# Weight parts stored in one piece, low halves split earlier, relative logits copied into the band's own space

### What does this kernel compute?

```python
def ffn(x):                                   # 8 experts, the best 2 weighted, plus a shared one
    scores = softmax(xt @ gate_w.T); topk_w, topk_i = top_k(scores, 2)
    for e in range(8):
        y = y + comb[:, e:e + 1] * (silu(xt @ w1[e]) * (xt @ w3[e]) @ w2[e])
    return y + silu(x @ sw1) * (x @ sw3) @ sw2
def attn(x):                                  # 16 heads of 8, 512 positions
    logits = einsum('bhqd,bhkd->bhqk', q, k) / sqrt(8)
    pos = rel_pos_logits(q, rel_emb)          # q . rel_emb[key - query], -1e8 where |key - query| > 99
    return (softmax(logits + pos) @ v) @ proj_w.T + proj_b
```

### What does the change do?

Each weight part (and each part of w2) is now contiguous in memory. GpSimd makes both low halves of the first three parts, not two. The table `LOW_AT` puts the low halves of parts 3 to 7 one round earlier in program order (rounds 0, 3, 6, 9, 12), and those of the last part two rounds earlier (round 15), and both high halves of part 3 are made in round 0. The ring `rl` is gone: pieces are copied into the place in `band` where the skewed group will be read back later. So no copy waits for a write; GpSimd fills the margins of 32 heads instead of 12, after all low halves are done. Writes and reads are issued in the order of `QUEUE`, where (0, n) is a write and (1, n) a read. The transposes back of job 1 stand one piece earlier.

```diff
-ROWS_RING, READ_LAG = 3, 2
+QUEUE = [(0, 0), (0, 1), (0, 2), (1, 0), (0, 3), (1, 1), (1, 2), (1, 3), (0, 4), (0, 5), (1, 4), (0, 6), (1, 5), (0, 7), (1, 6), (1, 7)]
...
-TH_RING, G_RING, GC_RING, DOWN_LAG, SPLIT_AHEAD = 3, 7, 4, 5, 3
-
-
-LOW_BY_POOL = 2
-HIGH_AT = {0: [("high", 3, 0)], 1: [("high", 3, 1)], 2: [("high", 4, 0)], 3: [("high", 4, 1)], 5: [("high", 5, 0)], 6: [("high", 5, 1)],
+TH_RING, G_RING, GC_RING, DOWN_LAG = 3, 7, 4, 5
+
+
+LOW_BY_POOL = 3
+LOW_AT = {0: (3,), 3: (4,), 6: (5,), 9: (6,), 12: (7,), 15: (8,)}
+HIGH_AT = {0: [("high", 3, 0), ("high", 3, 1)], 2: [("high", 4, 0)], 3: [("high", 4, 1)], 5: [("high", 5, 0)], 6: [("high", 5, 1)],
            8: [("high", 6, 0)], 9: [("high", 6, 1)], 11: [("high", 7, 0)], 12: [("high", 7, 1)], 14: [("high", 8, 0)], 15: [("high", 8, 1)]}
 
 
...
-            steps += [("low_part", n) for n, (a, _) in enumerate(PARTS) if n > 2 and a == u + SPLIT_AHEAD]
+            steps += [("low_part", n) for n in LOW_AT.get(u, ())]
         rounds.append(steps)
     return rounds
 
...
-    steps += [("drain", 1)] + [("piece", m) for m in range(PAIRS, PAIRS + 3)] + [("back", 1)]
-    steps += [("piece", m) for m in range(PAIRS + 3, 2 * PAIRS)]
+    steps += [("drain", 1)] + [("piece", m) for m in range(PAIRS, PAIRS + 2)] + [("back", 1)]
+    steps += [("piece", m) for m in range(PAIRS + 2, 2 * PAIRS)]
...
-        rl = sb("rl", [P, ROWS_RING * CHUNK])
-        rel, rel_rest, rel_high, rel_split = (rl[:, i * NJ * RW:(i + 1) * NJ * RW] for i in range(4))
+        rel, rel_rest, rel_high, rel_split = (band[:, 2 * WUP + i * NJ * RW:2 * WUP + (i + 1) * NJ * RW] for i in range(4))
...
-            heads = rl[:, n % ROWS_RING * CHUNK:(n % ROWS_RING + 1) * CHUNK].rearrange("p (h w) -> p h w", h=4)
+            heads = band[:, n * CHUNK:(n + 1) * CHUNK].rearrange("p (h w) -> p h w", h=4)
...
-                c = slice(*(2 * UNIT_AT[u] for u in PARTS[i]))
-                sp.dma_start(band[:, c], w13_d[:, c]).then_inc(s_w[i], 16)
+                c0, c1 = (2 * UNIT_AT[u] for u in PARTS[i])
+                sp.dma_start(band[:, c0:c1], w13_d[P * c0:P * c1].rearrange("(p c) -> p c", p=P)).then_inc(s_w[i], 16)
 
             def w2_in(n):
                 u0, u1 = W2_PARTS[n]
-                sp.dma_start(w2[:, u0:u1, :], w2_d[:, u0:u1, :]).then_inc(s_w2[n], 16)
+                whole = w2_d[P * D * u0:P * D * u1].rearrange("(p u d) -> p u d", p=P, d=D)
+                sp.dma_start(w2[:, u0:u1, :], whole).then_inc(s_w2[n], 16)
 
...
-                             rl[:, n % ROWS_RING * CHUNK:(n % ROWS_RING + 1) * CHUNK]).then_inc(s_rows[n], 16)
+                             band[:, n * CHUNK:(n + 1) * CHUNK]).then_inc(s_rows[n], 16)
 
             def read_rows(n):
                 qt, j = divmod(n, NJ)
                 for m in (n, qt * NJ + (j + 1) % NJ):
                     sp.wait_ge(s_rows[m], 16)
-                if n == 0:
-                    for done in low_done(len(PARTS) - 1):
-                        sp.wait_ge(*done)
                 src = bass.AP(rows_d.tensor, rows_d.offset + qt * P * ROW + j * CHUNK + PAD - (HALO - REACH), [[ROW - 1, P], [1, CHUNK]])
                 c0 = BAND_AT[qt] + j * CHUNK
                 sp.dma_start(band[:, c0:c0 + CHUNK], src).then_inc(s_band[n], 16)
 
             sp.wait_ge(s_pad, 2)
-            for n in range(GROUPS + READ_LAG):
-                if n < GROUPS:
-                    write_rows(n)
-                if n >= READ_LAG:
-                    read_rows(n - READ_LAG)
+            for back, n in QUEUE:
+                (write_rows, read_rows)[back](n)
...
-                heads = rl[:].rearrange("p (h w) -> p h w", w=WIN)
+                heads = band.rearrange("p (h w) -> p h w", w=WIN)
                 pool.wait_ge(s_relr, 7)
+                for done in low_done(len(PARTS) - 1):
+                    pool.wait_ge(*done)
                 nc.gpsimd.memset(heads[:, :, 0:PAD], NEG).then_inc(s_pad, 1)
                 nc.gpsimd.memset(heads[:, :, PAD + NREL:WIN], NEG).then_inc(s_pad, 1)
 
...
-                    if m // 2 >= ROWS_RING:
-                        dve.wait_ge(s_rows[m // 2 - ROWS_RING], 16)
...
-                    if m // 2 >= ROWS_RING:
-                        act.wait_ge(s_rows[m // 2 - ROWS_RING], 16)
...
-    w13 = np.concatenate([w[:, UNIT_AT[u0]:UNIT_AT[u1]] for u0, u1 in PARTS for w in (w1, w3)], 1)
-    same = {"w13": w13, "w2": w2,
+    w13 = [np.concatenate([w[:, UNIT_AT[u0]:UNIT_AT[u1]] for w in (w1, w3)], 1).ravel() for u0, u1 in PARTS]
+    same = {"w13": np.concatenate(w13), "w2": np.concatenate([w2[:, u0:u1].ravel() for u0, u1 in W2_PARTS]),
```

More of the change, by code:

```diff
@@ L312, in build_program @@
     x_d = given("x_in", [NT * P, D])
-    w13_d = given("w13_in", [D, 2 * WUP]); w2_d = given("w2_in", [P, NU, D])
+    w13_d = given("w13_in", [D * 2 * WUP]); w2_d = given("w2_in", [P * NU * D])
     small_d = given("small_in", [P, SMALL_AT[-1]]); wide_d = given("wide_in", [P, WIDE_AT[-1]])
@@ L332, in build_program @@
         w2 = sb("w2", [P, NU, D])
-        band = sb("band", [P, max(2 * WUP, BAND_AT[-1])])
+        band = sb("band", [P, BAND_AT[-1]])
         skew = [band[:, BAND_AT[qt]:BAND_AT[qt + 1]].rearrange("p (h w) -> p h w", h=H) for qt in range(QT)]
```

### Where does the old version spend its time?

How to read it: one execution, slowest core, us unless ns; L and a number is a source line. 1 busy time by engine, 2 the same in 40 slices (tenths; PEclk the granted TensorE clock), 3 DMA queues, 4 the chain that set the end, 5 groups by cost and what they waited for, 6 DMA issues and landing times.

```text
span 170.4 us, 3380 instructions; the slowest of 8 cores (165.3 to 170.4 us)
## 1 busy us (share of the span) xinstructions
PE 158.2 (93%) x1109; PEld 134.3 (79%) x1109; DVE 89.3 (52%) x284; ACT 88.3 (52%) x219; POOL 80.5 (47%) x112
## 2 busy tenths in 40 slices
PE   7893999999799999999999789999999799999992
PEld 7792888788588889999996578555776698999980
DVE  2449643535996448536442326978862374333321
ACT  3454457759845335576534363556554554653430
POOL 3623287688658646535560201555240106548550
PEclk9999599999999999999999969999999999999999
DMA  4899991000000000009791899955000000000001
GB/s 92 200 268 344 327 324 77 0 4 4 0 2 0 0 0 4 0 0 374 163 363 53 248 308 297 319 170 243 0 6 0 0 4 0 2 0 4 0 0 31
DMA packets 5872, 18.02 MB, mean 106 GB/s; under 512 B 736, under 2 KB 2016, under 8 KB 5728
## 3 DMA queue, kind: packets, MB, share of 16 engines
q1 hardware_dynamic: 5856, 17.82, 32.9%
HBM read 12.31 MB, written 5.51 MB: 105 GB/s over the span
## 4 chain that ended last, share of the span: by engine, by line
PE 76%; DVE 7%; DMA 7%; ACT 3%; issue 2%; SPq 2%; POOL 1%; DVEq 0%; ACTq 0%; POOLq 0%
PE bank L1066 19%; PE bank L1029 10%; PE bank L1030 9%; PE bank L1033 9%; PE bank L1159 6%; DMA band<-w_in 5%; PE bank L1181 4%; PE bank L1048 4%; PE bank L984 3%; DMA rel_rows<-rl 2%; PE bank L1146 2%; DVE g L728 2%; PE bank L1091 1%; DVE w_lo L809 1%; PE bank L1125 1%
## 5 line engine op out<-in xcount | busy, mean ns | idle before, releaser
L591 POOL TENSOR_TENSOR g<-g,weight 128x256 f32<-128x256 f32 (+1 forms) x66 | 54.2, 839 | 37.5 <-DVE g L728 21.9
L1029 PE MATMUL bank<-xhi,w_hi 128*128 128x256 f32 (+1 forms) x144 | 54.9, 381 | 5.1 <-DVE w_lo L809 4.1
L728 DVE TENSOR_TENSOR g<-th,bank 128x256 f32<-128x256 f32 (+1 forms) x66 | 29.7, 454 | 43.5 <-ACT th L863 40.3
L863 ACT ACTIVATE th<-bank 128x256 f32<-128x256 f32 (+1 forms) x72 | 29.6, 411 | 41.2 <-PE bank L1033 40.6
L1066 PE MATMUL bank<-g,w 128*128 128x256 f32 (+1 forms) x144 | 47.1, 415 | 0.0
L1033 PE MATMUL bank<-xlo,w_hi 128*128 128x256 f32 (+1 forms) x144 | 43.0, 298 | 0.0
L1030 PE MATMUL bank<-xhi,w_lo 128*128 128x256 f32 (+1 forms) x144 | 42.9, 298 | 0.0
L1029 PEld LDWEIGHTS bank<-xhi,w_hi 128*128 128x128 f32 x144 | 27.1, 188 | 10.1 <-issue 6.3
L1030 PEld LDWEIGHTS bank<-xhi,w_lo 128*128 128x128 f32 x144 | 27.1, 188 | 3.3 <-issue 0.4
L1033 PEld LDWEIGHTS bank<-xlo,w_hi 128*128 128x128 f32 x144 | 27.1, 188 | 0.3 <-DVE xlo L660 0.3
L1066 PEld LDWEIGHTS bank<-g,w 128*128 128x128 f32 x144 | 22.7, 192 | 1.4 <-issue 0.6
(11 more groups left out here) (107 smaller groups left out, 201.1 us busy)
## 6 DMA issues: line engine op xcount, KB each, us to landing
rel_rows<-rl SPq DMA_DIRECT2D x8, 656.0 KB, 6.8
band<-rel_rows SPq DMA_DIRECT2D x8, 656.0 KB, 6.6
band<-w_in SPq DMA_DIRECT2D x4, 384.0 KB, 9.1
sc<-pick_in SPq DMA_DIRECT2D x1, 1024.0 KB, 14.4
w<-w_in SPq DMA_DIRECT2D x2, 384.0 KB, 10.1
band<-w_in SPq DMA_DIRECT2D x1, 512.0 KB, 10.0
w<-w_in SPq DMA_DIRECT2D x1, 512.0 KB, 12.2
band<-w_in SPq DMA_DIRECT2D x1, 448.0 KB, 11.3
```

What stands on the lines that cost most here:

```text
L591: nc.gpsimd.tensor_tensor(gc[0:m, at, 0:w], g[0:m, n % G_RING, 0:w], weight[0:m, UNITS[u][0][0], 0:w], ALU.mult).then_inc(s_gc, 1)
L728: nc.vector.tensor_tensor(to, th[0:m, n % TH_RING, 0:w], h3, ALU.mult).then_inc(s_g, 1)
L863: nc.scalar.activation(th[0:m, n % TH_RING, 0:w], bank[0:m, b1, c1:c1 + w], ACT.Silu).then_inc(s_th, 1)
L1029: mm(out, hi_w[:, cols], hi_x, start=True, stop=False)
```

### How fast was the old version?

| what | value |
|---|---|
| median of 3 runs | 170.46 us (170.27 to 171.33) |
| the profiled execution's own time | 172.44 us |
| its spans: slowest core 0, all cores | 170.4 us, 165.3 to 170.4 us |
| busy on core 0: PE, DVE, ACT, POOL | 93%, 52%, 52%, 47% |
| chain that ended last: PE, DVE, DMA | 76%, 7%, 7% |
| granted TensorE clock, core 0, 97 to 105 us | 0.79 |
| the same, mean of the span | 0.980 |
| DMA share, 7 to 13 us and 13 to 16 us | 0.97 at 258 GB/s, 1.01 at 351 GB/s |

### What was predicted before the run?

TensorE, busy 93% of the span, was taken to bound the kernel. The sum was 170.5 - 1.3 - 1.0 - 3.4 + 0.3 = 165.1 us, stated as 165.3 us to allow for other cores; range 162.8 to 167.8 us.

### What happened to the run time?

The edit cost 2.4% of the run time.

The changed kernel takes 175.14 us (median of 6 runs, 174.25 to 186.43), the kernel before 170.39 us in the same comparison; the ratio is 1.0237, 95% interval 1.0183 to 1.0291. In the profiled executions five of the eight cores are slower than before and three faster: core 2 took 163.7 us (168.7 before) and core 5, now the slowest, 172.2 us (167.0 before); the execution took 174.38 us. In some executions, that of 186.43 us above all and in part the profiled one (median of its dies 166.6 and 170.5 us), one die ran slower than the other; the ratio leaves these out, and in the three that are left the cores took 164.0 to 173.9 us.

The account below looks back on a forecast made before the run.

Parts of the forecast that it names:

- a way to a time no faster: Rival: new write/read order serialises the second tile's transfers, scores wait, longer padding starves TensorE; 170.5 us; within 1% 0.07.
- the second tile's reads still come before its scores: At the second tile's band reads: by count they still precede its scores, so no time was charged.
- The predicted gain ahead of the scores: Before scoring: savings of 1.3, 1.0 and 3.4 us, less 0.3 us for GpSimd's longer padding.
- The ring of rows: ScalarE's 2.70 us wait goes, freeing TensorE's projections by 1.9 us; full clock gives about 1.5 us; together some 3.4 us.
- The earlier splits: TensorE's waits for VectorE's low halves: about 1.0 us back at part 3, 1.3 us at the last part.
- The padding: GpSimd's margins grow from 12 heads to 32, 1.38 us to about 3.7 us; charged 0.3 us.
- The base of the sum: The whole kernel's starting time, 170.5 us, from which the savings were subtracted.
- The contiguous layout: Weight loads: counted as nothing, since the queues already run at a share of 0.97 to 1.01.

### Why was the prediction wrong?

**The main cause: the order in which writes and reads of the band are issued.** The relative logits are written to memory in eight writes and come back into the band by eight reads, all issued by SyncE. The prediction named their new order as a way to a time no faster and priced it at 170.5 us, but in its sum it held that the second tile's reads still come before its scores. That is the step that failed. In the changed kernel SyncE issues write 6 behind a read that waits for write 5 to land, and write 7 behind a read that waits for write 6. Each write took 6.6 to 7.4 us from its release to its landing on the slowest core (from 91.62, 98.73 and 106.61 us), so the last two reads went out at 113.8 us and the first of them landed at 119.0. VectorE waited 6.2 us in two scores for the band, up to 7.8 us on another core. Behind the long wait the granted clock was at its lower level from 122 to 126 us (0.50; 0.79 on the mean of 116 to 132 us). With all four writes of the second tile issued before its reads, and nothing else altered, the kernel took 168.22 us instead of 175.14 (ratios to the kernel before 0.9848 and 1.0237), and no core took more than 166.2 us in any execution; in the profiled one none waited for the band, and the clock of that stretch was 1.00. The new order put alone into the kernel before made that slower too, 173.29 against 170.68 us.

**What the step left out.** The prediction gives no term for these transfers. By bytes alone they are short: 656 KB at the 316 GB/s that the kernel before moved from 97 to 105 us is about 2 us, an estimate. But a wait for landing empties the queue. Around the landing at 106.14 us the DMA engines moved 68, 16, 0 and 26 GB/s in four successive microseconds. So a link of 7.9 us (from 98.31 to 106.20 us) held about 5 us in which one read and one write moved, and about 3 us of next to nothing. The Trainium skill, "DMA: Bandwidth & Descriptors", section "Anatomy of one DMA", names for a transfer issued by GpSimd a fixed part of about 2.0 us beside the movement of the data, most of it the target's receipt for the last byte, ahead of which no semaphore fires. The trace of these transfers, issued by SyncE, agrees in kind: the engines were down to 0.17 by 104 to 105 us and the landing was seen at 106.14 us.

**The gain made the wait.** The predicted gain ahead of the scores did come: scoring began at 98.4 to 99.3 us on all cores instead of 99.6 to 105.1. That is earlier by 6.4 us on core 0, where the sum had 5.4 us, by 1.5 to 4.9 us on six cores and by 0.4 us on core 1. It moved the time by which the band is needed ahead by as much, and the prediction counted the earlier start as a gain alone. With the serial order in the kernel before, whose scores start at 100.6 to 106.1 us then, the scores waited for the band only 0.8 us on one core of eight.

**The ring of rows: right, but sized on one core.** I said that ScalarE's last copies would no longer wait for a write, that the projections would follow sooner and that they would run at full clock. The wait, 2.70 us on core 0 and 2.1 to 3.6 us over the cores, is gone, all eight copies take 3.25 us in one go, and the projection products take 1.10 us on every core. But only four cores ran them slower before (1.8 to 2.0 us); the four others had 1.10 us already, so the part of the gain that came from the clock was not there for them.

**The earlier splits: wrong.** I gave them 1.0 + 1.3 us. With the writes in front in both, the kernel with the old splits took 167.0 us and the one with the new ones 168.22 us. Their intervals overlap, so a loss isn't certain, but a gain of 2.3 us is ruled out. At the first place TensorE's waits went from 1.75 to 1.99 us on core 0, since VectorE has the same work to do and the gating now comes late; at the second from 1.33 to 0.43 us. The long first wait of 2.77 us that I started from was the slowest core's of one execution: there part 3 came at 11.68 us, on the other cores at 9.75 to 10.71, and they waited 0.7 to 1.6 us.

**The padding: right in length, too dear.** 3.52 us were measured for 3.7 forecast, and I charged 0.3 us. TensorE lists no wait in that stretch.

**The base of the sum was mis-sized.** I subtracted the savings of core 0 in the profiled execution from the median. But that execution took 172.44 us, 2.0 us over the median of 170.46, and core 0 had lost clock in two places (0.65 from 16 to 20 us, 0.79 from 97 to 105 us). Its span of 170.4 us and the 164.5 us of the profiled execution with all writes first differ by 5.9 us, near the 5.4 us of the sum; the medians of the two kernels differ by 170.68 - 168.22 = 2.5 us. So even without the fault in the order 165.3 us was too low. The four other executions with all writes first took 1.6 us more than the profiled one, and their slowest spans are longer by as much, 166.0 to 166.2 us: cores at a mean clock of 0.984 to 0.990. Two cores like these, in the changed kernel with the old order of writes and reads, lost clock behind the first waits, to 0.50 from 18 to 20 us. With all writes first and the old splits no profiled core did; that kernel took 167.0 us, 3.7 us less than the kernel before.

**Not told apart.** The contiguous layout and the transposes that stand one piece earlier were in every kernel timed here without the ring, and the low halves moved to GpSimd went with the new splits; no run has one of them alone. The prediction counted nothing for the layout.

### What carries over to other kernels?

An engine that issues transfers in program order and waits between them makes every wait a barrier for all that stands behind it: issue all transfers whose data is ready first, and only then those that wait for a landing. Count a chain of dependent transfers by its links and their time from issue to landing (here 6.6 to 7.4 us each), not by its bytes. And when work is pulled ahead, set each of its other inputs against the new time of need. Take the savings from an execution that is near the median, and from all cores: what the slowest core lost may be its own.

### What did the runs show of the hardware?

- A wait for landing costs more than the data: at one 656 KB write and one read in flight, 7.4 us passed from issue (98.73 us) to landing (106.14 us), while the engines moved data for about five of them, at 136 GB/s in the first and at 363 at most.
- Two reads issued just ahead of a write went with a later landing. In the kernel before, write 4 landed 4.1 us after its issue on core 0 (97.47 against 93.33 us), with a read issued behind it. With the new order alone, two reads had been issued from 87.3 us on and write 4 at 90.5 us; its landing released the ring's copies at 97.5 us on the same core, 6.9 us after its issue. Over the cores this was 3.6 to 5.1 us before and 4.3 to 7.1 us then. Which part of it the reads ahead make isn't told apart from the write issued right behind.
- The same wait brought a lower clock on some cores only. Behind waits of 1.2 and 0.8 us near 15 and 17 us the granted clock fell to 0.50 on two of eight cores in one profiled execution and on none in two others; behind waits for the band of 4.4 us it stayed at 1.00 on one core, and behind 3.3 us it fell to 0.50 on another.
- Once the ring's wait was gone the cores ran in step: their first scores began within 0.9 us of each other, before within 5.5 us.
